# Row maxima of causal scores: one masked reduction over a whole tile in place of a plain and a masked one

## What was changed

A piece that ends on the diagonal is read by one `tensor_tensor_reduce` over all its columns, with a mask of 512 columns of which the last 128 hold the triangle and the others zero; the operation also writes all these columns, as bf16, into a buffer that nobody reads. That buffer is now four rows of 512 columns laid over `attn`. Each row keeps two maxima in place of three. The second output buffer and the scaled output lie over `x1_lo` and `x1_hi`, which makes room. The mask that is loaded at the start is 128 x 512 in place of 128 x 128. The first sequence is still read plainly. Pieces that don't reach the diagonal are read as before.

```diff
-        tri_sb = sb("tri_sb", [P, P], F32)
+        tri_sb = sb("tri_sb", [P, BANK], F32)
...
-        o_second = sb("o_second", [P, S], F32)
-        o_bufs = (o_t, o_second)
-        o_scaled = sb("o_scaled", [P, S], F32)
...
+        o_second = x1_lo[:, :, :].rearrange("p c n -> p (c n)").bitcast(F32)
+        o_bufs = (o_t, o_second)
+        o_scaled = x1_hi[:, :, :].rearrange("p c n -> p (c n)").bitcast(F32)
...
+        dump_later = attn_flat.bitcast(BF16).rearrange("p (r n) -> p r n", n=BANK)
+        mx = sb("mx", [P, 2, HG, T, 2], F32)
...
                     for t, a, end, col in MX_UNITS[u]:
                         diag = end == (t + 1) * P
-                        wide = end - a - (P if diag else 0)
-                        if first(b):
-                            place = a // BANK if wide else 2
-                            op = dve.tensor_reduce(mx[:, g % 2, j, t, place:place + 1],
-                                                   psum[:, bank, col:col + end - a], AX.X, ALU.max)
-                            continue
-                        if wide:
-                            op = dve.tensor_reduce(mx[:, g % 2, j, t, a // BANK:a // BANK + 1],
-                                                   psum[:, bank, col:col + wide], AX.X, ALU.max)
-                        if diag:
-                            dumps[0] += 1
-                            op = dve.tensor_tensor_reduce(dump[:, dumps[0] % 4, :],
-                                                          psum[:, bank, col + wide:col + wide + P],
-                                                          tri_sb[:, :], 1.0, LOWEST, ALU.add, ALU.max,
-                                                          mx[:, g % 2, j, t, 2:3])
+                        found = mx[:, g % 2, j, t, int(diag):int(diag) + 1]
+                        if diag and not first(b):
+                            dump = dump_first if first(b) else dump_later
+                            op = dve.tensor_tensor_reduce(dump[:, bank % 4, col:col + end - a],
+                                                          psum[:, bank, col:col + end - a],
+                                                          tri_sb[:, BANK - end + a:BANK], 1.0, LOWEST,
+                                                          ALU.add, ALU.max, found)
+                        else:
+                            op = dve.tensor_reduce(found, psum[:, bank, col:col + end - a], AX.X, ALU.max)
                     op.then_inc(mx_read, 1)
```

More of the change, by code:

```diff
@@ L230, in build @@
         x1_lo = sb("x1_lo", [P, NC, S], F16)
+        o_second = x1_lo[:, :, :].rearrange("p c n -> p (c n)").bitcast(F32)
+        o_bufs = (o_t, o_second)
+        o_scaled = x1_hi[:, :, :].rearrange("p c n -> p (c n)").bitcast(F32)
         y = sb("y", [P, 4, D], F32)
         recip = sb("recip", [P, T, HG], F32)
-        mx = sb("mx", [P, 2, HG, T, 3], F32)
+        dump_first = y[:, :, :].rearrange("p t d -> p (t d)").bitcast(BF16).rearrange("p (r n) -> p r n", n=BANK)
+        dump_later = attn_flat.bitcast(BF16).rearrange("p (r n) -> p r n", n=BANK)
+        mx = sb("mx", [P, 2, HG, T, 2], F32)
         m_col = sb("m_col", [P, P], F32)
@@ L236, in build @@
         m_parts = sb("m_parts", [HG * T, 3, P], BF16)
-        dump = sb("dump", [P, 4, P], BF16)
         stats = sb("stats", [P, T, 6], F32)
@@ L1062, in _ @@
         def _(dve):
-            dumps = [0]
             SWAP = [i ^ HG for i in range(32)]
@@ L1141, in rope_first @@
                 dve.tensor_copy(id_bf[:, :], id_sb[:, :]).then_inc(mask_ready, 1)
-                dve.tensor_copy(tri_bf[:, :], tri_sb[:, :]).then_inc(mask_ready, 1)
+                dve.tensor_copy(tri_bf[:, :], tri_sb[:, BANK - P:BANK]).then_inc(mask_ready, 1)
                 add(0)
@@ L1434 @@
         "ident": np.eye(P, dtype=np.float32),
-        "tri": np.where(col <= row, 0.0, -1.0e38).astype(np.float32),
+        "tri": np.concatenate([np.zeros((P, BANK - P)), np.where(col <= row, 0.0, -1.0e38)], 1).astype(np.float32),
         "xt": np.ascontiguousarray(np.asarray(L0_attn_x).transpose(0, 2, 1)),
```

## What the kernel has to compute

```
for each of 8 sequences of 1024 rows x 256:
    q, k, v = x @ wq, x @ wk, x @ wv          # 16 heads of 16 columns, rotary on q and k
    scores  = q @ k.T / 4                      # 1024 x 1024 for each head
    scores  = where(column <= row, scores, -inf)
    o       = softmax(scores) @ v
    x       = layernorm(x + o @ wo)
    h       = relu(concat(x, -x) @ (+-1)) ...  # 512 -> 1024 -> 1024 -> 256
    x       = layernorm(x + h)
```

## The kernel as it stood

| what | value |
|---|---|
| time, median of 3 runs | 1846.21 us (1844.88 to 1849.94) |
| time of the profiled execution | 1845.76 us |
| span of its trace | 1843.9 us |
| TensorE busy | 1760.9 us, 96% |
| VectorE busy | 1392.7 us, 76% |
| ScalarE busy | 833.0 us, 45% |
| GpSimd busy | 409.4 us, 22% |
| mean granted TensorE clock | 0.992 |
| plain reductions of the maxima (L1234) | 1120 of them, 574.0 us busy |
| masked ones (L1238) | 896 of them, 235.1 us busy |

### One profiled run, no edit

How to read it: one execution, slowest core, us unless ns; L and a number is a source line. 1 busy time by engine, 2 the same in 40 slices (tenths; PEclk the granted TensorE clock), 3 DMA queues, 4 the chain that set the end, 5 groups by cost and what they waited for, 6 DMA issues and landing times.

```text
span 1843.9 us, 45696 instructions
## 1 busy us (share of the span) xinstructions
PE 1760.9 (96%) x18945; PEld 925.9 (50%) x18945; DVE 1392.7 (76%) x4327; ACT 833.0 (45%) x987; POOL 409.4 (22%) x379
## 2 busy tenths in 40 slices
PE   7799999999999999999999999999999999999798
PEld 3344555454554545545545455544555455554454
DVE  8885698848987589875998669886698857988233
ACT  3566223752247431573227732177223762247521
POOL 6313111222113220131202312023110232113100
PEclk9999999999999999999999999999999999999999
DMA  7522540334212523216212164032540335302000
GB/s 199 142 74 52 122 104 14 90 91 111 70 40 67 133 66 81 71 28 160 68 48 79 33 148 103 13 84 49 126 104 13 84 74 115 88 20 61 8 1 23
DMA packets 71936, 140.97 MB, mean 76 GB/s; under 512 B 17393, under 2 KB 36593, under 8 KB 65777
## 3 DMA queue, kind: packets, MB, share of 16 engines
q1 hardware_dynamic: 71728, 138.06, 30.6%
HBM read 73.80 MB, written 57.41 MB: 71 GB/s over the span
## 4 chain that ended last, share of the span: by engine, by line
PE 71%; DVE 10%; ACT 7%; issue 6%; DMA 4%; POOL 2%; SPq 0%; POOLq 0%; DVEq 0%
PE psum L609 21%; PE psum L579 19%; PE psum L682 9%; PE psum L568 6%; PE psum L595 6%; ACT region L861 5%; PE psum L533 4%; PE psum L509 3%; DMA k_st<-scratch 3%; DVE mx L1234 3%; DVE mx L1230 2%; PE psum L776 2%; PE psum L498 2%; POOL rstd L976 1%; DVE dump L1238 1%
## 5 line engine op out<-in xcount | busy, mean ns | idle before, releaser
L861 ACT ACTIVATE region<-psum 128x1024 f32<-128x1024 f32 x576 | 555.9, 1027 | 236.4 <-PE psum L609 235.9
L1234 DVE TENSOR_REDUCE mx<-psum 128x1 f32<-128x512 f32 (+2 forms) x1120 | 574.0, 525 | 101.6 <-PE psum L609 93.0
L579 PE MATMUL psum<-region,w 128*128 128x512 f16 x2048 | 519.9, 378 | 0.0
L609 PE MATMUL psum<-k_st,q_st 96*32 96x512 bf16 (+11 forms) x3768 | 451.2, 329 | 25.9 <-DVE mx L1230 7.4
L854 ACT ACTIVATE region<-psum 128x512 f16<-128x512 f32 x256 | 152.9, 597 | 557.2 <-PE psum L579 445.0
L609 PE MATMUL psum<-q_st,k_st 99*32 99x512 bf16 (+4 forms) x5976 | 328.9, 327 | 19.8 <-ACT region L861 12.4
L682 PE MATMUL psum<-region,v_all 128*32 128x256 f32 (+3 forms) x4096 | 321.0, 406 | 5.4 <-issue 3.3
L985 POOL TENSOR_SCALAR_AFFINE_SELECT region<-region 128x512 f32<-128x512 f32 x256 | 170.2, 684 | 653.7 <-ACT region L861 652.8
L579 PEld LDWEIGHTS psum<-region,w 128*128 128x128 f16 x2048 | 195.1, 97 | 213.4
L609 PEld LDWEIGHTS psum<-k_st,q_st 96*32 96x32 bf16 (+3 forms) x3768 | 150.5, 96 | 249.6 <-DVE mx L1238 49.1
L1238 DVE CUSTOM_DVE_ANT_0 dump<-psum,tri_sb 128x128 bf16<-128x128 f32 x896 | 235.1, 281 | 0.0
(11 more groups left out here) (116 smaller groups left out, 1261.6 us busy)
## 6 DMA issues: line engine op xcount, KB each, us to landing
scratch<-parts SPq DMA_DIRECT2D x62, 384.0 KB, 4.4
q_st<-scratch SPq DMA_DIRECT2D x31, 768.0 KB, 7.5
k_st<-scratch SPq DMA_DIRECT2D x31, 768.0 KB, 9.0
scratch<-parts SPq DMA_DIRECT2D x62, 256.0 KB, 4.5
x_res<-in_x SPq DMA_DIRECT2D x8, 1024.0 KB, 10.1
out<-y SPq DMA_DIRECT2D x16, 512.0 KB, 3.0
scratch<-parts SPq DMA_DIRECT2D x62, 128.0 KB, 4.3
region<-in_xt SPq DMA_DIRECT2D x7, 1024.0 KB, 11.4
```

What stands on the lines that cost most here:

```text
L579: mm = pe.matmul(psum[:, q, :], w1[:, c, o * P:(o + 1) * P], a[:, c, :], start=(c == 0 and i == 0), stop=(c == 7 and i == 1), skip_group_c ...
L609: mm = pe.matmul(psum[i:i + columns[0], bank, col:col + n], weights[..., at + i:at + i + columns[0]], moving, start=start, stop=stop, skip ...
L861: act.activation(probs[:, U % RING, 2 * h:2 * h + 2, :], psum[:, 2 * h:2 * h + 2, :], ACT.Exp, scale=SCALE).then_inc(exp_done, 1)
L1234: op = dve.tensor_reduce(mx[:, g % 2, j, t, a // BANK:a // BANK + 1], psum[:, bank, col:col + wide], AX.X, ALU.max)
```

## Expected

TensorE, busy 96%, was taken as the limit, with VectorE mattering where TensorE waits for late-read banks. Of 47 us shed by VectorE, 8 us was taken between bounds of 5 and 18, giving 1838 us, range 1826 to 1846.

## Timing with the edit

The edit hardly moved the run time (-0.48%).

The changed kernel takes 1838.51 us (median of 6 runs, 1836.47 to 1840.65), and the kernel before, on the same chips, 1847.04 us (6 runs, 1844.88 to 1849.94). The ratio is 0.9952, 95% interval 0.9940 to 0.9964: faster by 0.48%, about 8.9 us (the two medians alone differ by 8.5 us).

A forecast was written before the change was run, and what follows sets the result against it.

The forecast's parts named there:

- The size of one saving: Diagonal pieces on VectorE: merging removes an instruction's fixed part, 0.07 us for each of 672 reductions, 47 us in all.
- A masked column costs what a plain one costs: VectorE's reads of diagonal pieces: a masked column is as dear as a plain one, 0.13 us for 128.
- the way to a slower kernel: Wide masked read holds VectorE some 0.1 us longer than the pair; about 1860 us; chance of slower 0.07.
- What lies on the path: VectorE's maxima: 5 us by the chain's share, 18 us by 261 weight-load waits at 0.07 us; 8 us taken.
- The mask's load and the buffers: Mask load at the start grows by 192 KB, under 1 us; buffers laid over others bring no new wait.

## Review

### Why the prediction was right

**The cause.** The kernel became 8.9 us faster because 672 reductions on VectorE are gone, each of which had held it for about 0.07 us besides its columns, and because at some of these places TensorE was waiting for VectorE to free a bank of scores: TensorE's loads of weights waited 90.4 us for these reads before and 70.6 us after. With only the instruction put back, as a reduction of one column ahead of each merged read, the kernel took 1845.77 us, ratio 0.9997 (0.9985 to 1.0009) to the kernel before. With the two reads put back and all else of the change kept, it took 1847.44 us, ratio 0.9999 (0.9987 to 1.0012).

**The size of one saving** had been put at 0.47 + 0.20 - 0.60 = 0.07 us, from the distances between starts of a few reads, and the sum at 47 us of VectorE's time. This term was too large. The medians over all reads give 0.674 - 0.617 = 0.057 us at 512 columns, 0.060 at 384 and 0.063 at 256, so about 40 us; VectorE's recorded busy time fell by 36.2 us. The fixed part itself was right: a reduction of one column holds VectorE 0.071 us (median). The Trainium skill, VectorE: DVE Perf Modes, in its section on the TRN2 errata, gives a VectorE operation from PSUM to SBUF 120 cycles besides its columns, at 0.96 GHz 0.125 us; by that an estimate of the shed time would be 672 x 0.125 = 84 us. For instructions behind one another the traces give less than half of that: the fixed part is 0.07 us of VectorE's time, as the next one starts before the record of the last one ends (a record of 0.68 us, the next start after 0.60 us).

**A masked column costs what a plain one costs.** This had been read from pieces of 128 columns alone. It nearly holds for wide ones: the medians are 0.482 us masked and 0.468 plain for 384 columns, 0.617 and 0.603 for 512. The 0.01 us between them is what the 0.07 us above lost. The Trainium skill, VectorE: DVE Perf Modes, in the section on the perf-mode tier table, has `tensor_reduce` and the two-input `tensor_tensor` with a PSUM operand both at one element per cycle; by that, if the masked reduction goes like `tensor_tensor`, a column should cost the same in either. The traces agree to 0.005 us for 128 more columns (from 256 to 384 columns 0.132 us plain and 0.137 masked, from 384 to 512 0.135 in both). So the way to a slower kernel, a wide masked read 0.1 us longer than the pair, with 1860 us, did not come.

**What lies on the path** had been bounded by two numbers: 5 us, from the maxima's share of the chain of waits, and 18 us, from 261 waits of the weight loads at 0.07 us each; a gain of 8 us was taken, 8.9 came. The gain did lie between the two numbers, and both were bad as values. The chain gives VectorE only the time in which it runs through VectorE. That the smaller waits beside it count too is the likeliest reason why 5 us was too little, but was only argued. The waits of the loads fell by 90.4 - 70.6 = 19.8 us, over twice the gain. At the one place looked at closely, a load of the kernel before waited 0.41 us, but by the trace matmuls ahead of it filled all but 0.15 us of that. The choice of 8 between them was judgement, not derivation, and that it came so close is in part luck: 8 of 47 us shed is 17%, while about 40 us were shed and 8.9 of them, 22%, came out. The one was put too high and the other too low.

**Where it comes out** had been left open. Merging only beside the perceptron gave 3.3 us (ratio 0.9982, 0.9969 to 0.9994), only beside the attention 5.9 us (0.9968, 0.9954 to 0.9982). Of a sequence's 96 merged pieces 52 stand beside the perceptron; of their 52 x 0.06 = 3.1 us of VectorE time, 3.3 / 7 = 0.47 us a sequence or 15% came out. Of the 44 x 0.06 = 2.6 us beside the attention it was 5.9 / 7 = 0.84 us or 32%. VectorE is busier beside the perceptron (91% against 69% of the time), but in the fifth sequence of the kernel before the weight loads waited for the maxima 9 times there, 3.7 us in all, and 29 times beside the attention, 9.7 us in all. With everything merged the loads waited 8.7 us less beside the perceptron and 12.4 us less beside the attention, all sequences together. The gain goes with these waits, not with VectorE's load, as far as two stages can show it. The intervals of the two parts overlap; that the perceptron stretch shrinks by 0.46 us in each sequence when its pieces are merged, and by nothing when only the others are, is what settles its part.

**Where the rest of the shed time went.** VectorE's waits for scores grew from 93.0 to 124.3 us, by 31.3. With the 5.1 us by which the trace is shorter, that makes up, to 0.2 us, the 36.2 us of recorded busy time that are gone. The saving mostly lets VectorE arrive earlier and wait longer.

**The mask's load and the buffers** had been given under 1 us and nothing. Nothing of either shows: the kernel that keeps both and merges nothing stands at ratio 0.9999, though its interval of 0.9987 to 1.0012 would hide a microsecond. The first sequence ended at 209.27 us in the trace after and at 206.99 us before, which looks like the larger load; but with the same mask and a reduction of one column added it ended at 206.70 us, and with all but the merging at 210.87 us.

### What to carry to other kernels

Cost an instruction that is to be merged away by the distance between starts in a back-to-back stretch, not by its record's length: here 0.07 us for the fixed part and not the 0.15 that a record of one column lasts. Take the distance over many reads: the last 0.01 us was worth 7 us of 47. Then ask per stage what part of it another engine waited for; about 22% of the shed time came out (8.9 of 40 us), and the stage with the highest VectorE share gave the least of it. The chain's share gave too little and the sum of weight-load waits too much, so take them as a bracket and neither as the value. Compare stretches between the same two instructions to place a gain that a single span hides. Those of the perceptron repeat here to 0.02 us from sequence to sequence; those of the attention, the last one apart, differ by 1 to 2 us and place nothing so fine.

### What the runs showed of the hardware

The start of a launch varies by about half of the effect that was studied, and the granted clock of TensorE goes with it (it has two levels, 1.2 and 2.4 GHz; a mean under 1.00 means that part of the stretch ran at the lower). From 80 to 120 us, kernel before, the layout without the merging, and after (in this order; the last three columns are clock, DMA share and GB/s):

```profile
80.00:120.00 40.00, 34.34 (x813) 17.63 (x812) 31.85 (x67) 23.14 (x26) 9.15 (x12) 1.00 0.35 95
```

```profile
80.00:120.00 40.00, 33.75 (x729) 17.12 (x721) 28.34 (x60) 21.46 (x24) 6.18 (x10) 0.91 0.36 99
```

```profile
80.00:120.00 40.00, 34.38 (x777) 18.19 (x773) 30.60 (x64) 22.32 (x24) 6.84 (x12) 0.96 0.37 103
```

With a mean granted clock of 1.00, 0.91 and 0.96 in this stretch, the first sequence ended at 206.99, 210.87 and 209.27 us. The other three traces fit: 206.70 us at 1.00 with the reductions of one column, 209.80 and 209.22 us at 0.96 with the merging beside the perceptron or the attention alone. That the clock is the cause is not shown.

The masked read's second record, the readout of the accumulator, costs VectorE next to nothing: its start and that of the next instruction fall together (901.82 us both times in the kernel after) in a back-to-back stretch, and over all such places of that trace the distance is 0 in the median and 0.004 us in the mean.
